# Slot one-hots of the odd chunks built on ScalarE by Abs and Relu

**Profiler page.** The page is one execution under the profiler, slowest core; times in us unless marked ns, Lnnn a source line. Parts: engine busy times, 40 slices in busy tenths (PEclk is TensorE's granted clock), DMA queues, the critical chain, the costliest instruction groups (busy, mean ns, idle before and its releaser), DMA issues.

```text
span 2377.5 us, 35606 instructions
## 1 busy us (share of the span) xinstructions
PE 1638.3 (69%) x9417; PEld 1355.1 (57%) x9417; DVE 1360.4 (57%) x4063; ACT 531.7 (22%) x1838; POOL 1158.8 (49%) x1235
## 2 busy tenths in 40 slices
PE   5686666666774566767767667676676675889994
PEld 3375555555551355556556455555565564789993
DVE  8999677777772444445444344354444444556666
ACT  1121000000000022212222122122222221566662
POOL 0366556565555443443544534435444444017774
PEclk8898788788785677877777778777777777999997
DMA  6113222222223232222222322223223223233334
GB/s 168 35 38 92 76 70 71 64 73 71 64 59 87 69 92 74 90 86 70 90 87 75 96 75 90 86 70 93 83 73 95 78 87 106 80 114 114 114 115 133
DMA packets 71672, 202.35 MB, mean 85 GB/s; under 512 B 22769, under 2 KB 25030, under 8 KB 70757
## 3 DMA queue, kind: packets, MB, share of 16 engines
q0 software_dynamic: 48048, 116.84, 18.1%
q1 hardware_dynamic: 23584, 85.04, 11.0%
HBM read 160.49 MB, written 41.17 MB: 85 GB/s over the span
## 4 chain that ended last, share of the span: by engine, by line
PE 43%; DVE 19%; issue 19%; another core or an unknown queue 10%; DVEq 4%; ACT 3%; DMA 1%; POOL 0%; SPq 0%; ACTq 0%; POOLq 0%
PE bank L1596 13%; PE bank L1570 12%; PE bank L1589 7%; PE bank L1546 5%; PE bank L1516 4%; DVE big_a L987 3%; DVEq L1062 2%; DVE big_a L983 2%; DVE big_b L1059 2%; DVE big_c L1053 1%; PE bank L1578 1%; DVE big_c L1178 1%; DVE listed L926 1%; DVE w_ih L926 1%
## 5 line engine op out<-in xcount | busy, mean ns | idle before, releaser
L529 POOL DMA_INDIRECT big_a<-support_scratch,stg_g x636 | 601.8, 946 | 702.6 <-ACT stg_g L609 524.4
L1059 DVE TENSOR_TENSOR big_b<-big_b,bank 125x256 f32 x881 | 367.4, 417 | 674.0 <-remote 472.0
L1596 PE MATMUL bank<-big_c 128*128 128x125 f32 x3648 | 517.9, 287 | 274.3 <-issue 229.6
L1596 PEld LDWEIGHTS bank<-big_c 128*128 128x128 f32 x3648 | 478.6, 198 | 310.9 <-issue 277.8
L1570 PE MATMUL bank<-big_a,big_c 128*125 128x256 f32 x1272 | 471.7, 476 | 140.6 <-issue 103.8
L1570 PEld LDWEIGHTS bank<-big_a,big_c 128*125 128x125 f32 x1272 | 254.8, 236 | 225.2 <-issue 196.9
L1053 DVE TENSOR_SCALAR big_c<-consts_sb,listed 128x125 f32<-128x125 f32 x881 | 307.3, 349 | 75.2 <-issue 42.7
L502 POOL DMA_INDIRECT big_a<-support_scratch,stg_g x245 | 233.2, 952 | 192.2 <-ACT stg_g L609 125.5
L1546 PE MATMUL bank<-big_a,big_c 128*125 128x256 f32 x490 | 170.7, 482 | 154.8 <-issue 81.4
L1589 PEld LDWEIGHTS bank<-xt,w_ih 128*128 128x128 f32 x1600 | 231.0, 211 | 28.2 <-ACT xt L583 11.9
L1589 PE MATMUL bank<-xt,w_ih 128*128 128x125 f32 x1600 | 234.1, 294 | 2.0 <-ACT xt L583 1.9
(11 more groups left out here) (238 smaller groups left out, 1699.8 us busy)
## 6 DMA issues: line engine op xcount, KB each, us to landing
big_c<-gate_input_scratch SPq DMA_DIRECT2D x64, 508.0 KB
gate_input_scratch<-pr SPq DMA_DIRECT2D x50, 508.0 KB
big_a<-support_scratch,stg_g POOLq DMA_INDIRECT x881
support_scratch<-pr SPq DMA_DIRECT2D x12, 448.0 KB
big_b<-in_x SPq DMA_DIRECT2D x2, 1904.0 KB
out<-big_a SPq DMA_DIRECT2D x2, 1456.0 KB
big_b<-in_x SPq DMA_DIRECT2D x1, 1792.0 KB
out<-big_a SPq DMA_DIRECT2D x1, 1344.0 KB
```

What stands on the lines that cost most here:

```text
L529: pool.indirect_dma_start(out=ring[:, s, :], out_offset=None, in_=sup_d, in_offset=bass.IndirectOffsetOnAxis(ap=stg_g[:, q, n:n + 1], axis ...
L1059: V.tensor_tensor(at, at, bank[4 + s % PSR][0:SEGS, 0:D], ALU.add).then_inc(added, 1)
L1596: return mm(bank[b + x][:, c * SEGS:(c + 1) * SEGS], w_hh[:, k, g:g + P], h_s[:, q, k, :], start=False, stop=True, skip_group_check=True)
```

**Timings so far.**

| what | us |
|---|---|
| median of three runs | 2381.73 |
| the profiled execution, its own time | 2379.27 |
| its span | 2377.5 |
| busy in the span: PE / DVE / ACT / POOL | 1638.3 / 1360.4 / 531.7 / 1158.8 |
| first build of the unrolled chunks begins | 123.67 |
| last build of the unrolled chunks ends | 203.06 |
| stretch 160 to 200: PE / DVE / ACT / POOL busy, of 40 | 34.25 / 39.79 / 7.34 / 37.91 |
| stretch 232 to 698 (the loop): PE / DVE / ACT / POOL busy, of 466 | 309.42 / 349.24 / 16.27 / 276.12 |

**Task.**

```python
# N = 6250 nodes, D = 256, E = 100000 edges, dst sorted ascending
h = layernorm(x)
support = h @ W_gnn.T + b_gnn
messages = support[src_node] * edge_weight[:, None]        # gather by edge
x = x + segment_sum(messages, dst_node, num_segments=N)    # sum by node
x = x + lstm_with_gated_prefix_sums(layernorm(x))          # 50 steps side by side in 125 segments
```

**Change tried.** For odd chunks (`q == 1`) VectorE no longer builds `slot_h`. ScalarE does, in `odd_slots`: it negates the 20 slot numbers of the chunk, writes |iota - slot| for each of the 20 columns, and then Relu(1 - that) over all 2560 elements in place. In the first stage it does so ahead of every fourth support copy, in the loop at the end of its round. Four semaphores are added; the odd product waits for `odd_r` as well.

```diff
+            def odd_slots(m):
+                act.wait_ge(permed, m * 2 + 2)
+                nc.scalar.activation(less_slot[:], quad[:, ds(m * 2 + 1, 1), 2, :].rearrange("p o c -> p (o c)"), ACT.Copy,
+                                     scale=-1.0).then_inc(negated, 1)
+                act.wait_ge(negated, m + 1)
+                for c in range(CC):
+                    ins = nc.scalar.activation(slot_h[:, 1, c, :], iota[0:EP, :], ACT.Abs, bias=less_slot[:, c:c + 1])
+                ins.then_inc(apart, 1)
+                act.wait_ge(apart, m + 1)
+                nc.scalar.activation(slot_h[:, 1], slot_h[:, 1], ACT.Relu, bias=ones[0:EP, 0:1], scale=-1.0
+                                     ).then_inc(odd_r, 1)
...
             for t in range(NB):
                 if t == UNSCALED:
                     act.wait_ge(scaled, 1)
+                if t == EARLY:
+                    act.wait_ge(numbered, 1)
+                if t in range(EARLY, EARLY + PORTIONS[0] * BESIDE, 2 * BESIDE):
+                    odd_slots((t - EARLY) // (2 * BESIDE))
                 copy_support(t)
...
             for q in range(2):
                 stage_values(K0 + q, q)
+            odd_slots(M0)
             with act.Fori(1, TIL[0] // RING) as it:
...
                 copy_records(it + (M0 - 1))
                 stage_rows(it + (M0 - 1))
+                odd_slots(it + M0)
...
             numbers_of(0, PORTIONS[0])
+            V.memset(pause[:, 0:1], 0.0).then_inc(numbered, 1)
...
-                V.tensor_tensor(slot_h[:, q], s.broadcast_to([EP, CC, P]), several(iota[0:EP, :], CC), ALU.is_equal)
+                if q == 0:
+                    V.tensor_tensor(slot_h[:, q], s.broadcast_to([EP, CC, P]), several(iota[0:EP, :], CC), ALU.is_equal)
...
-            def permute(k, q, free, b):
+            def permute(k, q, pair, free, b):
                 pe.wait_ge(built, k + 1)
                 if q == 0:
                     pe.wait_ge(evac, free)
+                else:
+                    pe.wait_ge(odd_r, pair + 1)
```

More of the change, by code:

```diff
@@ L138, in build @@
         gate = sb("gate", [SEGS, 2])
+        less_slot = sb("negated_slots", [EP, CC])
         flat_a = big_a[:].rearrange("p b f -> p (b f)")
@@ L251, in build @@
         built = sem("chunk_onehots_ready")
+        numbered = sem("slot_numbers_ready")
+        negated = sem("slots_negated")
+        apart = sem("slot_distances_ready")
+        odd_r = sem("odd_chunk_slot_onehots_ready")
         permed = sem("chunk_permuted")
@@ L1533, in _ @@
             for k in range(PORTIONS[0]):
-                permute(k, k % 2, k // 2 + 1, k // 2 % 2)
+                permute(k, k % 2, k // 2, k // 2 + 1, k // 2 % 2)
                 for n in range(BESIDE):
@@ L1561, in _ @@
                         tile(it * RING + s, s, it + (s // RING + 1))
-                    permute(it * 2 + (K0 + q), q, it + (M0 + 2), 1)
+                    permute(it * 2 + (K0 + q), q, it + M0, it + (M0 + 2), 1)
             for s in range(whole * RING, TIL[0]):
```

**Forecast.** VectorE was taken to set the first stretch's pace, and VectorE and TensorE to take turns in the tile loop. 2381.7 - 20 (loop) + 6 (first stretch) gave about 2368 us, range 2346 to 2388.

**Outcome.** Change in run time: +0.83%.

Over 12 runs each the changed kernel took 2397.88 us (2380.74 to 2412.54) and the kernel before 2379.42 us (2369.31 to 2388.23): ratio 1.0083, 95% interval 1.0054 to 1.0112. The time lies above the forecast range of 2346 to 2388 us, and on the other side of the kernel before. (The quotient of the two medians is 1.0078.

A forecast was written before the change was run, and what follows sets the result against it.

The forecast's parts named there:

- The loop, forecast 20 us shorter: Tile loop: only part of VectorE's saved 42 us is on the path; a third to a half taken, 20 us less.
- VectorE's 42 us: Tile loop: VectorE loses one slot one-hot in each pair, 15 of 2.815 us, or 42 us.
- The unrolled chunks, forecast 6 us longer: First stretch, ten chunks: a pair becomes a chain through ScalarE, 17.5 us against 15.9; over five pairs 6 us more.
- two terms: First stretch's chain for a pair: 4.9 us for the odd product, and two support tiles of about 1.3 us each.
- ScalarE's cost, forecast 9 us a pair: ScalarE, each pair: 20 Abs at 0.31 us, one Relu at 1.8 to 2.3 us, and the negation: about 9 us.
- The strongest way to the other side, a slow Abs that makes gathers late: Abs 0.45 us or more, first stretch 20 us longer, late gathers eat the loop's gain: 2405 us; over 1% slower 0.09.

**Why the prediction missed: the loop gives nothing back.**

The main cause, outright: the change takes some 57 us of one-hots off VectorE, and with these one-hots built by no engine at all the time fell by about 9 us in the unrolled chunks (ratio 0.9963) and not at all in the loop (1.0025). In the unrolled chunks, where the 9 us were, the new chain through ScalarE costs more than they are; in the loop VectorE's builds were not what held a round.

**The loop, forecast 20 us shorter: this step failed.** The forecast took a third to a half of VectorE's 42 us, since TensorE waited 64 us there for VectorE. With ScalarE building the odd one-hots in the loop alone the kernel was at 1.0014 (1.0002 to 1.0026), 3 us slower and not 20 faster. A wait shows who came last, not what the round would be without it. With the odd one-hots built by nobody in the loop, neither VectorE nor ScalarE, the kernel took 2364.44 us against 2360.24: ratio 1.0025, not faster. With 19 of a round's 40 products left out too it was at 1.0006. With half of the loop's gathers left out, and all work of VectorE and TensorE kept, it was at 0.9504: a round of 31 us became 23.7 us, VectorE was busy 98% of it, and the time in which TensorE stood still for no visible reason (53.5 us of 310) left the list of its waits. So the number of gathers is what a round of the loop depends on, and most likely through TensorE's pace: with all gathers TensorE paused 11 times, up to 1.9 us, between products of one chunk that had nothing to wait for, and with half of them never. What was taken off VectorE became idle time of it: in the loop its busy time fell from 355.6 to 317.9 us, and the loop went from 475.8 to 484.3 us in one execution each (in kernels that leave its work as before it varied from 463.5 to 475.8 us).

The sign of this was in the profile of before: of 466 us in the loop TensorE was busy 309 and waited 64 for VectorE, and 80 of the remaining 93 us were "issue" ahead of its tile products. The forecast passed over it. In which way gathers slow TensorE is open. The rows are there in time (issued 11.7 us or more ahead after the first eight), and GpSimd's issue of them (0.95 us each and 0.30 us between) and their transfers were cut together, so the runs do not part the two. Nor are the gathers the only limit: with half of them, taking VectorE's odd one-hots and 19 of 40 products off as well gave 11.7 us, where 40 or more were to be expected had the gathers been all that held it back. The Trainium skill, "SBUF — State Buffer", section "SBUF: two separate sides", states that a DMA cannot be slowed by a compute operation, "and vice versa". The runs here show a large effect of gathers on the pace of the matmul loop; whether it acts in SBUF at all they do not show, and the measured loop decides what the gathers cost.

**The unrolled chunks, forecast 6 us longer: right in mechanism and nearly in size.** The chain of ScalarE's work, the odd product and two supports was put at 17.5 us a pair and measured 17.8, 17.6 and 16.1 us in three pairs in turn. The stretch up to the loop grew by 6.9 us in the profile, and with ScalarE's one-hots in these chunks alone the kernel was at 1.004 (1.0021 to 1.0058), +9.4 us. With the same relief of VectorE but no work on ScalarE it was at 0.9963, -8.8 us. Part of the agreement is luck, as two terms were off in opposite ways: the product behind ScalarE's work took 6.2 to 6.4 us in three of the five pairs, not 4.9, and the two support tiles 2.0 us, not 2.6. The longer products come from the clock. TensorE now waited 2.6 us for ScalarE ahead of each of four odd products. In three of them the granted clock was 0.50 (read from 158 to 161, 175 to 178 and 209 to 212 us) and they took 6.16 to 6.35 us; in the fourth it stayed at 1.00 and the product took 4.70 us. In the kernel before, with waits of at most 1.6 us, it was 1.00 from 137 to 218 us. The two levels are 1.2 and 2.4 GHz. The Trainium skill, "TensorE: Matmul & The Clock Gate", section "What's actually happening", has throttled as the default state, which activity releases; three of the four waits agree with it, and the fourth shows no fall.

**ScalarE's cost, forecast 9 us a pair: nearly right.** It is 8.6 us: 5.96 us for 20 Abs, 2.44 us for the Relu and about 0.2 us for the negation. The Relu alone lies above its estimate of 1.8 to 2.3 us.

**The strongest way to the other side, a slow Abs that makes gathers late: not what happened.** The direction came out, the reason did not. The Abs took 0.298 us each and not 0.45 or more, and the first stretch grew by 6.9 us and not 20. With ScalarE's one-hots in the loop alone the kernel was at 1.0014, no worse than with nobody building them (1.0025). So no run shows a cost of ScalarE's work there.

**What stays open.** The two halves of the change, each in a kernel of its own, sum to +0.54% (1.004 and 1.0014) where the whole has +0.83%, with an interval from 0.54 to 1.12%. The whole was not run beside them, so whether anything is left over cannot be told. In the kernel before with one more met wait on TensorE's queue the time was the same (0.9998), so a wait by itself is not it. Nor is it shown why the kernel got slightly slower when VectorE was relieved in the loop (1.0014 and 1.0025, both clear of 1). In the changed kernel's trace TensorE also paused 8 times, 15.5 us in all, ahead of products of chunks in the loop, where it was 8.5 us in 11 pauses before; single executions do not tell whether the change does that.

**What to carry to other kernels.**

Before work is moved off an engine, find what the stretch costs with that work gone, on no engine; here this would have shown +0.25% in the loop and -0.4% in the unrolled chunks. Idle time of TensorE that the profile puts down to "issue" is a wait like others: when it is as large as the waits on the engine to be relieved, the limit may be elsewhere, and leaving out part of each suspect in turn (here builds, products, gathers) can find it. An engine with idle time works through its queue in order, so new work on it belongs where nothing behind it in that queue is waited for; in the unrolled chunks it stood between two supports' copies and the next product, and made a serial chain of what had been side by side.

**What the runs showed of the hardware.**

- Gathers weigh on a loop in which, past its start, they are never late. 16 of them a round from GpSimd, each landed some 2.5 us after its issue and, after the first eight, issued 11.7 us or more before its use, and the loop takes 475.8 us; with 8 a round 356.1 us, at a granted clock of 0.93 instead of 0.81. With 16, TensorE pauses inside a run of products that wait for nothing (8.5 us in 11 pauses); with 8, never.
- A wait of 2.6 us ahead of a run of 40 matmuls was followed three times of four by the lower clock level, and the run took 6.16 to 6.35 us instead of 4.70.
- Leaving out products need not save time: with 1119 matmuls in place of 1690 in the loop the granted clock was 0.71 instead of 0.80, and the kernel's time stayed that of the kernel before (1.0006).
- ScalarE's activations of 125x128 follow each other every 0.298 us, though each record is 0.387 us long; one of 125x2560 takes 2.43 us. So 20 small ones cost 5.96 us and one over the same elements 2.43. The Trainium skill, "Advanced Engine Details and Errata", section "The Read-Write Bubble", has a latency exposed between instructions of ScalarE and VectorE, and large tiles as the way around it; these rows agree in that, though the records of neighbours overlap by 0.09 us.
- One more wait of TensorE ahead of each odd chunk's products, already met, had no effect on time: 0.9998 (0.9981 to 1.0015).
